# One 1024-column eviction for a unit instead of two of 512, and head tables behind the spectrum splits on GpSimd

## The chip, the cores and the metric

The kernel runs on the 8 cores of one Trainium2 chip, each on 8 of 64 images, with no exchange between them. The metric is the device time of the slowest core in microseconds (us). TensorE (PE) multiplies, ScalarE (ACT), VectorE (DVE) and GpSimd (POOL) work on elements, and SyncE (SP) issues the transfers.

## The reference

A Fourier tower, then two transformer layers over tokens. The change touches the tower alone:

```python
h = conv1x1(concat([x, grid]), p_w, p_b)          # 64 images, 64 x 64, 32 channels
for i in range(4):
    x1 = fourier_layer(h, fw[i])                  # rfft2, 12 x 12 modes at two corners, mixed, irfft2
    x1 = relu(conv1x1(x1, w1_w[i], w1_b[i]))
    x1 = conv1x1(x1, w2_w[i], w2_b[i])
    h = h + x1
h = conv1x1(relu(conv1x1(h, q1_w, q1_b)), q2_w, q2_b)   # 4 middle channels, then 1
# then two layers of: h += attention(layernorm(h)); h += experts(layernorm(h))
```

## The kernel before, in words

The tower never holds h as images. It keeps the low modes of h (`t.s_acc`) and adds each layer's contribution there, and it sums the head's first product over the layers (`t.acc`). A layer l of four runs on TensorE in this order, which is written out by hand:

1. For l above 0: two shares of the head product of the layer before (`fill(2)`), then `d_product` for three groups g: the x transform of the split y spectrum `t.gs`, into the PSUM places LEFT. ScalarE copies groups 0 and 2 to `t.d` (L857), VectorE group 1 (L967).
2. `lift` (L512) of the three groups: `t.d` by w2, into RIGHT. VectorE adds to `t.s_acc`. Then `transposes` (L523) with fills between, `mix` (L541) with the mode weights, `to_channels`, `w1_mix`, and the first `t_product`.
3. The unit loop, n from 0 to 7 (a unit is 4 of the 32 channels in two pairs of two). `u_product(l, n)` (L599) is the y inverse transform, 12 products of 512 columns into two PSUM places, one for each pair i. In every second unit `t_product` (L576) of the next two units follows. Then comes `g_product(l, n - 1)` (L615), 24 products of 48 columns, or in the last layer `q_product(l, n - 1)` (L637), 12 products. After the loop come g(7), or q(7).

Numbers are carried as a high and a low part in 16 bits. For a unit ScalarE writes `t.r[0]` = relu(u) (L891) and VectorE `t.r[1]` = relu(u) − high (L1023), each in two instructions, one for a pair and PSUM bank of 512 columns. ScalarE also copies T (L848, two banks in one instruction) and the g product (L901 to `g_full`, L903 for the last two units), VectorE takes T's low part (L958) and the last two units' (L1028). Units alternate between the banks U0, U1 and Q0, Q1 (G0, G1 in the last layer). `u_product` of unit n waits until `r_low` has freed the banks of n − 2.

Every engine runs its instructions in order and waits on semaphores. GpSimd's order is written out too. `q_split(l)` makes the head tables of layer l: three operations on 2048 columns (L341, L344, L346). `g_split(l)` splits the g products of six units out of a ring of two `g_full` buffers (L351, L353). `head_share(l)` adds the two halves of `t.q_sum` to `t.acc` (L359), each with a step of `acc_rdy`. `t.q_sum` is a view of `t.d`: so for l above 1 both engines that write `t.d` first wait for it, at lines 854 and 965:

```python
if l > 1:
    act.wait_ge(acc_rdy, 2 * l)
```

`acc_rdy` is 2 once the image part is in, 4 after `head_share(1)` and 6 after `head_share(2)`. `q_split(1)` is read by layer 2's fills, `q_split(2)` by layer 3's, `q_split(3)` by layer 3's unit loop. The tables of layer l overwrite those of l − 2, so `q_split(l)` waits until the product of layer l − 2 is done.

Of the kernel before, what the change touches and what calls it, by code (L numbers as in the profile page):

```python
# [14 lines left out]
OG, O4, Y32 = 8, 4, 32  # L15
OP, O2, KYP = 16, 2, 16
COLS = B * S
# [212 lines left out]
def build_program(nc, d, out):  # L230
    f32 = mybir.dt.float32
    ALU, ACT, X_AXIS = mybir.AluOpType, mybir.ActivationFunctionType, mybir.AxisListType.X
    with ExitStack() as ctx:
# [1 line left out]
        t = allocate(nc, ctx, d)  # L235
        c = t.c
        T = ctx.enter_context(nc.psum_tensor("bank_t", [128, 2 * COLS], f32))
        U0, U1, G0, G1, Q0, Q1 = (ctx.enter_context(nc.psum_tensor("bank_" + n, [128, COLS], f32)) for n in ("u0", "u1", "g0", "g1", "q0", "q1"))
        T0, T1 = T[:, 0:COLS], T[:, COLS:2 * COLS]
        LEFT, RIGHT = (T0, T1, U0[:]), (U1[:], G0[:], G1[:])  # L240
        W1_BANKS = (T0, U1[:], T1, G0[:])
        MIX = (RIGHT, LEFT, RIGHT)
        TB, UB, GB, QB = (T0, T1), (U0, U1), (G0, G1), (Q0, Q1)
        FULL = ((0, 1, 4, 6, 7), (0, 1, 2, 3))
        HID_BANKS, Y_BANKS = (T0, T1, U0[:]), (U1, G0, G1, Q1)
        UNITS = L * OG
        SUMS = 5

# [36 lines left out]
        def u_banks(l, n):  # L285

            if n % 2 == 0:
                return UB
            return QB if l < L - 1 else GB

        def experts_of(n):

# [2 lines left out]
        with nc.Block() as block:  # L295
# [33 lines left out]
            def _(pool):  # L329
# [18 lines left out]
                def g_split(l):  # L348
                    for n in range(GP):
                        pool.wait_ge(g_full, l * GP + n + 1)  # L350
                        P.tensor_copy(y_spectrum(t, 0, n), t.g_full[n % 2]).then_inc(gp_high, 1)  # L351
                        pool.wait_ge(gp_high, l * GP + n + 1)
                        P.tensor_tensor(y_spectrum(t, 1, n), t.g_full[n % 2], y_spectrum(t, 0, n), ALU.subtract).then_inc(gp_low, 1)  # L353
# [15 lines left out]
                for h in range(2):  # L369
# [2 lines left out]
                    pool.wait_ge(acc_img, h + 1)  # L372
                    P.tensor_tensor(v, v, t.g2[:, None, S * h:S * h + S].broadcast_to((128, B, S)), ALU.add).then_inc(acc_rdy, 1)

                q_split(2)
                g_split(1)
                head_share(1)
                q_split(3)
                g_split(2)
                head_share(2)  # L380


# [70 lines left out]
            def _(pe):  # L453
                mm, tr = nc.tensor.matmul, nc.tensor.transpose

                def keep_warm(count, bank=Q1):

                    for _ in range(count):
                        mm(bank[:], t.zeros[:].broadcast_to((128, 128)), t.zeros[:].broadcast_to((128, COLS)), start=True, stop=True)  # L459

                pe.wait_ge(warm, 1)
                keep_warm(WARM_START)
# [116 lines left out]
                def u_product(l, n):  # L579


                    pe.wait_ge(t_high, l * OG // 2 + n // 2 + 1)
                    if n == 1 and l == 0:

                        pe.wait_ge(grid_sb, 1)
                    elif n == 1 and l < L - 1:

                        pe.wait_ge(q_out, 2 * l)
                    elif n == 1:
                        pe.wait_ge(wvo_sb, 2)  # L590
                    for step, (a, b, k) in enumerate((a, b, k) for a, b in ((0, "h"), (0, "l"), (1, "h")) for k in range(2)):
                        if step == 4:
                            pe.wait_ge(t_low, l * OG // 2 + n // 2 + 1)
                        for i in range(2):
                            if step == 0 and n >= 2:

                                pe.wait_ge(r_low, 2 * (l * OG + n - 2) + i + 1)
                            own = slice(32 * (2 * (n % 2) + i), 32 * (2 * (n % 2) + i) + 32)
                            last = mm(u_banks(l, n)[i][:], c["inv_y_" + b][own, 128 * k:128 * k + 128], t.t1[a][own, n // 2 % 2, k], start=(step == 0), stop=(step == 5))  # L599
                            if step == 5:  # L600
                                last.then_inc(u_ps, 1)

                def g_product(l, n):

                    if n >= 2:

                        pe.wait_ge(g_full, l * GP + n - 1)
                    for i in range(2):
                        pe.wait_ge(r_high, 2 * (l * OG + n) + i + 1)
                        for q in range(BQ):  # L610
                            o = GB[n % 2][:, 96 * q:96 * q + 96].rearrange("p (m o) -> p m o", o=O4)[:, :, O2 * i:O2 * i + O2]
                            for a, b in ((0, "h"), (0, "l"), (1, "h")):
                                if a == 1 and q == 0:
                                    pe.wait_ge(r_low, 2 * (l * OG + n) + i + 1)
                                last = mm(o, t.r[a][:, n, i, 128 * q:128 * q + 128], c["fwd_y_" + b], start=(a == 0 and b == "h"), stop=(a == 1))  # L615
                    last.then_inc(g_ps, 1)

                def q_product(l, n, pairs=(0, 1)):

                    first, final = n == 0 and l < L - 1, n == OG - 1 and l != L - 2  # L620
                    last_unit = l * OG + n == UNITS - 1
                    if n == 0:
                        pe.wait_ge(q_rdy, 2 * l + 2)
                    if l == 0 and n == 0:
                        pe.wait_ge(head_w, 2)

                    pe.wait_ge(r_low, 2 * (l * OG + (n if l == L - 1 else OG - 1) + (0 if last_unit else 1)))
                    if last_unit:

                        pe.wait_ge(r_high, 2 * UNITS)  # L630
                    for i in pairs:
                        for step, (a, b) in enumerate(((0, 0), (0, 1), (1, 0))):
                            if last_unit and a == 1:
                                pe.wait_ge(r_low, 2 * (l * OG + n) + i + 1)
                            for h in range(2):
                                half = slice(64 * h, 64 * h + 64)
                                last = mm(QB[h][:], t.q[b][half, l % 2, 2 * n + i].rearrange("p m y -> p (m y)"), t.r[a][half, n, i],  # L637
                                          start=(first and i == 0 and step == 0), stop=(final and i == 1 and step == 2))
                    if 1 in pairs:
                        last.then_inc(q_ps, 1)  # L640
# [189 lines left out]
            def _(act):  # L830
# [11 lines left out]
                def t_high_part(l, p):  # L842
                    n = l * OG // 2 + p
                    act.wait_ge(t_ps, n + 1)
                    if n >= 2:

                        act.wait_ge(u_ps, 4 * (n - 2) + 4)
                    A(t.t1[0][:, n % 2].rearrange("p k (b x) -> p k b x", x=S), T[:].rearrange("p (b k x) -> p k b x", k=2, x=S), cp).then_inc(t_high, 1)  # L848

                for l in range(L):  # L850
# [28 lines left out]
                    if 0 < l < L - 1:  # L879

                        act.wait_ge(q_ps, l * OG)
                        for h in range(2):
                            A(t.q_sum[:, h], QB[h][:], cp).then_inc(q_out, 1)
                    for n in range(OG + 1):
                        if n < OG:
                            for h in range(2):
                                act.wait_ge(u_ps, 2 * (l * OG + n) + h + 1)
                                if l > 0 and h == 0:

                                    act.wait_ge(q_ps, (l - 1) * OG + n + 1)  # L890
                                A(t.r[0][:, n, h], u_banks(l, n)[h][:], ACT.Relu).then_inc(r_high, 1)  # L891
                        if n % 2 == 0 and n // 2 + 1 < OG // 2:
                            t_high_part(l, n // 2 + 1)
                        if n >= 1 and l < L - 1:
                            act.wait_ge(g_ps, l * OG + n)
                            g = GB[(n - 1) % 2][:, 0:BQ * 96].rearrange("p (n o) -> p n o", o=O4)
                            if n - 1 < GP:
                                if n >= 3:

                                    act.wait_ge(gp_low, l * GP + n - 2)  # L900
                                A(t.g_full[(n - 1) % 2], g, cp, scale=GS_SCALE / G_SCALE).then_inc(g_full, 1)  # L901
                            else:
                                A(y_spectrum(t, 0, n - 1), g, cp, scale=GS_SCALE / G_SCALE).then_inc(g_high, 1)  # L903
# [44 lines left out]
            def _(dve):  # L948
# [12 lines left out]
                for l in range(L):  # L961
# [56 lines left out]
                        V.tensor_tensor(t.wvo_l[0:64], G0[0:64, 0:D], t.wvo_h[0:64], ALU.subtract).then_inc(wvo_sb, 1)  # L1018
                    for n in range(OG + 1):
                        if n < OG:  # L1020
                            for h in range(2):
                                dve.wait_ge(r_high, 2 * (l * OG + n) + h + 1)
                                V.scalar_tensor_tensor(t.r[1][:, n, h], u_banks(l, n)[h][:], 0.0, t.r[0][:, n, h], ALU.max, ALU.subtract).then_inc(r_low, 1)  # L1023
                        if n % 2 == 0 and n // 2 + 1 < OG // 2:
                            t_low_part(l, n // 2 + 1)
                        if n - 1 >= GP and l < L - 1:
# [302 lines left out]
```

## Time and profile before

| | us |
|---|---|
| median of 3 runs | 285.37 (284.67 to 285.55) |
| profiled execution, time | 287.88 |
| its span on the slowest core | 285.9 |
| spans of the 8 cores | 278.2 to 285.9 |
| busy: PE, DVE, ACT, POOL | 271.3, 166.3, 127.2, 111.4 |

The span runs from the first to the last instruction of a core. Busy time of PE counts matmuls whose ends are modelled, so overlapping ones make it look dense. Granted clock is the share of full speed that TensorE's clock was given: 1.00 is 2.4 GHz and 0.50 is 1.2 GHz.

### The profile page before, as it was taken

The page shows a single profiled execution, that of the slowest core. Times are in us where ns is not written, and L with a number is a line of the kernel's source. Part 1 is how long each engine was busy: PE and PEld are TensorE (multiplying, and loading weights), DVE is VectorE, ACT ScalarE, POOL GpSimd, SP SyncE. Part 2 cuts the span into 40 slices and gives each one's busy share as a digit, 9 for nine tenths or more (in the row PEclk, how much of TensorE's full clock was granted, in tenths as well). Part 3 has the DMA queues.
Part 4 walks back from the last instruction along what each step waited for, and adds up shares of the span by engine and source line. Part 5 has one row for each costly group of instructions (what it writes and reads, how often), then busy time and mean ns, then how long its engine had stood idle before and what let it go on. Part 6 is the DMA issues. An engine that isn't in the chain of part 4 may idle for free.

```text
span 285.9 us, 7252 instructions; the slowest of 8 cores (278.2 to 285.9 us)
## 1 busy us (share of the span) xinstructions
PE 271.3 (95%) x3115; PEld 183.3 (64%) x3115; DVE 166.3 (58%) x371; ACT 127.2 (44%) x241; POOL 111.4 (39%) x95
## 2 busy tenths in 40 slices
PE   8999899999999999999999989999999988999892
PEld 4779855668876565779846648797544345466452
DVE  5072658755446567372556673537375476787784
ACT  2042657742346568241648661445254441370240
POOL 5000069699400699300009999930000012173113
PEclk9999999999999999999999999999999989799999
DMA  6999700000180000000710000000000000000000
GB/s 142 318 289 357 224 1 2 3 2 2 37 284 14 2 2 2 2 0 2 236 59 1 3 2 3 2 2 0 2 0 2 0 0 2 0 3 0 0 2 18
DMA packets 3365, 14.50 MB, mean 51 GB/s; under 512 B 905, under 2 KB 1094, under 8 KB 3206
## 3 DMA queue, kind: packets, MB, share of 16 engines
q1 hardware_dynamic: 3248, 13.94, 15.5%
q8 instruction: 25, 0.41, 0.6%
q10 hardware_dynamic: 86, 0.09, 0.1%
q14 instruction: 6, 0.05, 0.1%
HBM read 13.91 MB, written 0.13 MB: 49 GB/s over the span
## 4 chain that ended last, share of the span: by engine, by line
PE 76%; DVE 13%; POOL 4%; ACT 3%; issue 2%; DMA 1%; DVEq 0%; ACTq 0%; POOLq 0%
PE bank_q L637 14%; DVE y_split L1005 6%; PE bank_u L599 6%; PE bank_q L459 5%; PE bank_g L541 5%; PE bank_q L599 4%; PE bank_u L541 4%; PE bank_t L576 4%; PE bank_g L615 3%; PE bank_g L512 3%; PE bank_t L541 3%; PE bank_t L650 2%; PE bank_g L599 2%; DVE r_l L1023 2%; PE bank_u L512 2%
## 5 line engine op out<-in xcount | busy, mean ns | idle before, releaser
L341 POOL TENSOR_TENSOR q_full<-pack_rest,q_w_spread 128x2048 f32<-128x2048 f32 x4 | 14.8, 3710 | 87.3 <-PE bank_q L637 53.9
L1023 DVE SCALAR_TENSOR_TENSOR r_l<-bank_u,r_h 128x512 f16<-128x512 f32 x32 | 20.6, 686 | 22.7 <-ACT r_h L891 22.6
L409 POOL TENSOR_TENSOR s_block_diagonal<-s_block_diagonal,minus_half 128x2 f32<-128x2 f32 x8 | 5.6, 696 | 58.3 <-DVE s_block_diagonal L1071 58.3
L459 PE MATMUL bank_q<-zeros 128*128 128x512 f16 x75 | 25.3, 472 | 0.9 <-DVE zeros L950 0.9
L637 PE MATMUL bank_q<-r_h,q_h 64*128 64x512 f16 x128 | 25.8, 380 | 0.0
L637 PE MATMUL bank_q<-r_l,q_h 64*128 64x512 f16 x128 | 25.5, 376 | 0.0
L637 PE MATMUL bank_q<-r_h,q_l 64*128 64x512 f16 x128 | 25.5, 376 | 0.0
L891 ACT ACTIVATE r_h<-bank_u 128x512 f16<-128x512 f32 x32 | 17.4, 595 | 15.7 <-PE bank_u L599 15.7
L958 DVE TENSOR_TENSOR t_l<-bank_t,t_h 128x1024 f16<-128x1024 f32 x16 | 19.6, 1225 | 7.4 <-ACT t_h L848 5.7
L615 PEld LDWEIGHTS bank_g<-pack_half,r_h 128*128 128x128 f16 x384 | 16.1, 96 | 6.8 <-issue 3.8
L576 PEld LDWEIGHTS bank_t<-pack_half,y_split 112*128 112x128 f16 x256 | 14.4, 98 | 8.8 <-issue 6.4
L615 PE MATMUL bank_g<-pack_half,r_l 128*128 128x48 f16 x192 | 17.7, 183 | 1.8 <-DVE r_l L1023 1.3
L576 PE MATMUL bank_t<-pack_half,y_split 112*128 112x128 f16 x256 | 17.9, 220 | 1.4 <-DVE y_split L1005 1.4
L615 PE MATMUL bank_g<-pack_half,r_h 128*128 128x48 f16 x384 | 18.9, 183 | 0.2
L848 ACT ACTIVATE t_h<-bank_t 128x1024 f16<-128x1024 f32 x16 | 16.4, 1026 | 5.6 <-PE bank_t L576 5.6
L353 POOL TENSOR_TENSOR gs_l<-mode_products,gs_h 128x384 f16<-128x384 f32 x18 | 18.0, 1000 | 1.4
L1023 DVE SCALAR_TENSOR_TENSOR r_l<-bank_q,r_h 128x512 f16<-128x512 f32 x24 | 15.4, 683 | 4.2 <-ACT r_h L891 4.2
L615 PEld LDWEIGHTS bank_g<-pack_half,r_l 128*128 128x128 f16 x192 | 15.0, 96 | 2.6 <-DVE r_l L1023 2.5
L599 PE MATMUL bank_u<-t_h,pack_half 32*128 32x512 f16 x128 | 16.6, 377 | 0.0
L346 POOL TENSOR_TENSOR q_l<-q_full,q_h 128x2048 f16<-128x2048 f32 x4 | 16.3, 4080 | 0.3
L863 ACT ACTIVATE s_block_diagonal<-bank_t 32x384 f32<-32x384 f32 x16 | 7.7, 481 | 18.8 <-PE bank_t L523 18.6
L541 PE MATMUL bank_g<-mode_weights,s_block_diagonal 128*64 128x64 f32 x256 | 15.9, 279 | 0.0
(268 smaller groups left out, 621.8 us busy)
## 6 DMA issues: line engine op xcount, KB each, us to landing
mode_weights<-in_w_modes SPq DMA_DIRECT2D x12, 768.0 KB, 7.9
mode_weights<-in_split SPq DMA_DIRECT2D x1, 2024.0 KB, 11.2
pack_rest<-in_rest SPq DMA_DIRECT2D x1, 831.5 KB, 13.9
head_acc<-in_x_head SPq DMA_DIRECT2D x4, 128.0 KB, 12.3
pack_half<-in_half SPq DMA_DIRECT2D x1, 312.0 KB, 13.8
pack_token<-in_token SPq DMA_DIRECT2D x1, 298.0 KB, 17.4
pack_fwd<-in_fwd SPq DMA_DIRECT2D x1, 160.0 KB, 2.9
pack_first<-in_first SPq DMA_DIRECT2D x1, 134.0 KB, 3.1
```

The lines of the kernel that those rows point to most:

```text
L353: P.tensor_tensor(y_spectrum(t, 1, n), t.g_full[n % 2], y_spectrum(t, 0, n), ALU.subtract).then_inc(gp_low, 1)
L459: mm(bank[:], t.zeros[:].broadcast_to((128, 128)), t.zeros[:].broadcast_to((128, COLS)), start=True, stop=True)
L541: last = mm(o[:, :, j], t.s_bd[:, g, j, :, 2 * x3 + p], t.modes[l % 2][:, g, j, 2 * x3 + p], start=True, stop=True)
L576: last = mm(T[:, 128 * b:128 * b + 128], t.ys[0:112, b, 8 * p:8 * p + 8].rearrange("p a n -> p (a n)"), c["inv_x_h" if i == 0 else "inv_x_ ...
L599: last = mm(u_banks(l, n)[i][:], c["inv_y_" + b][own, 128 * k:128 * k + 128], t.t1[a][own, n // 2 % 2, k], start=(step == 0), stop=(step = ...
L615: last = mm(o, t.r[a][:, n, i, 128 * q:128 * q + 128], c["fwd_y_" + b], start=(a == 0 and b == "h"), stop=(a == 1))
L637: last = mm(QB[h][:], t.q[b][half, l % 2, 2 * n + i].rearrange("p m y -> p (m y)"), t.r[a][half, n, i], start=(first and i == 0 and step = ...
L848: A(t.t1[0][:, n % 2].rearrange("p k (b x) -> p k b x", x=S), T[:].rearrange("p (b k x) -> p k b x", k=2, x=S), cp).then_inc(t_high, 1)
L891: A(t.r[0][:, n, h], u_banks(l, n)[h][:], ACT.Relu).then_inc(r_high, 1)
L958: V.tensor_tensor(t.t1[1][:, n % 2].rearrange("p k (b x) -> p k b x", x=S), T[:].rearrange("p (b k x) -> p k b x", k=2, x=S), t.t1[0][:, n ...
L1005: V.tensor_tensor(t.ys[LO:LO + ROW, b, :, 0:KY], W1_BANKS[b // 2][64 * (b % 2):64 * (b % 2) + ROW, 0:C * KY].rearrange("p (a n) -> p a n", ...
L1023: V.scalar_tensor_tensor(t.r[1][:, n, h], u_banks(l, n)[h][:], 0.0, t.r[0][:, n, h], ALU.max, ALU.subtract).then_inc(r_low, 1)
```

## The change

Four two-bank PSUM tensors T, U, G and Q take the place of T and six one-bank ones; the banks and their use stay. `u_product` steps `u_ps` once for a unit instead of once for each pair, ScalarE and VectorE each write a unit's part by one instruction of 1024 columns, and the waits on `r_high` and `r_low` count units. GpSimd runs `g_split(1)` ahead of `q_split(2)`, and `g_split(2)` ahead of `q_split(3)`; each head share still follows the tables.

```diff
@@ gpsimd
+                g_split(1)
                 q_split(2)
-                g_split(1)
                 head_share(1)
+                g_split(2)
                 q_split(3)
-                g_split(2)
                 head_share(2)
@@ u_product
                         for i in range(2):
-                            if step == 0 and n >= 2:
-                                pe.wait_ge(r_low, 2 * (l * OG + n - 2) + i + 1)
+                            if step == 0 and i == 0 and n >= 2:
+                                pe.wait_ge(r_low, l * OG + n - 1)
...
-                            last = mm(u_banks(l, n)[i][:], c["inv_y_" + b][own, 128 * k:128 * k + 128], ...)
-                            if step == 5:
-                                last.then_inc(u_ps, 1)
+                            last = mm(u_banks(l, n)[:, COLS * i:COLS * i + COLS], c["inv_y_" + b][own, 128 * k:128 * k + 128], ...)
+                    last.then_inc(u_ps, 1)
@@ g_product
+                    pe.wait_ge(r_high, l * OG + n + 1)
                     for i in range(2):
-                        pe.wait_ge(r_high, 2 * (l * OG + n) + i + 1)
                         for q in range(BQ):
...
                             for a, b in ((0, "h"), (0, "l"), (1, "h")):
-                                if a == 1 and q == 0:
-                                    pe.wait_ge(r_low, 2 * (l * OG + n) + i + 1)
+                                if a == 1 and q == 0 and i == 0:
+                                    pe.wait_ge(r_low, l * OG + n + 1)
@@ q_product
-                    pe.wait_ge(r_low, 2 * (l * OG + (n if l == L - 1 else OG - 1) + (0 if last_unit else 1)))
+                    pe.wait_ge(r_low, l * OG + (n if l == L - 1 else OG - 1) + (0 if last_unit else 1))
                     if last_unit:
-                        pe.wait_ge(r_high, 2 * UNITS)
+                        pe.wait_ge(r_high, UNITS)
...
                             if last_unit and a == 1:
-                                pe.wait_ge(r_low, 2 * (l * OG + n) + i + 1)
+                                pe.wait_ge(r_low, UNITS)
@@ scalar, unit loop
-                            for h in range(2):
-                                act.wait_ge(u_ps, 2 * (l * OG + n) + h + 1)
-                                if l > 0 and h == 0:
-                                    act.wait_ge(q_ps, (l - 1) * OG + n + 1)
-                                A(t.r[0][:, n, h], u_banks(l, n)[h][:], ACT.Relu).then_inc(r_high, 1)
+                            act.wait_ge(u_ps, l * OG + n + 1)
+                            if l > 0:
+                                act.wait_ge(q_ps, (l - 1) * OG + n + 1)
+                            A(t.r[0][:, n].rearrange("p i n -> p (i n)"), u_banks(l, n)[:], ACT.Relu).then_inc(r_high, 1)
@@ vector, unit loop
-                            for h in range(2):
-                                dve.wait_ge(r_high, 2 * (l * OG + n) + h + 1)
-                                V.scalar_tensor_tensor(t.r[1][:, n, h], u_banks(l, n)[h][:], 0.0, t.r[0][:, n, h], ALU.max, ALU.subtract).then_inc(r_low, 1)
+                            dve.wait_ge(r_high, l * OG + n + 1)
+                            V.scalar_tensor_tensor(t.r[1][:, n].rearrange("p i n -> p (i n)"), u_banks(l, n)[:], 0.0, t.r[0][:, n].rearrange("p i n -> p (i n)"),
+                                                   ALU.max, ALU.subtract).then_inc(r_low, 1)
```

## Rows read from the trace of the kernel before

**Rows 1.** The cores: span and mean granted clock of core 6.

```profile
core 6: 285.9 us, clock 0.986
```

**Rows 2.** Windows: unit loops of layers 1, 2, 0: length, busy of engines, clock, DMA.

```profile
95.22:115.89 20.67, 20.05 (x336) 12.14 (x338) 14.20 (x20) 15.14 (x28) 19.82 (x17) 1.00 0.01 2
...
149.83:170.84 21.01, 20.26 (x338) 12.13 (x340) 14.25 (x20) 15.18 (x28) 20.10 (x17) 1.00 0.01 3
40.70:61.36 20.66, 20.04 (x338) 12.17 (x340) 15.08 (x22) 14.19 (x26) 17.28 (x16) 1.00 0.01 3
```

**Rows 3.** Timeline of GpSimd: start, us, what, idle before.

```profile
58.97 1.00 POOL L353 TENSOR_TENSOR gs_l<-mode_products,gs_h 128x384 f16<-128x384 f32 x1
59.93 3.71 POOL L341 TENSOR_TENSOR q_full<-pack_rest,q_w_spread 128x2048 f32<-128x2048 f32 x1
...
69.72 1.04 POOL L371 TENSOR_TENSOR head_acc<-head_acc,w_image 128x512 f32<-128x512 f32 x1
...
95.37 3.71 POOL L341 TENSOR_TENSOR q_full<-pack_rest,q_w_spread 128x2048 f32<-128x2048 f32 x1 [20.91 <-PE bank_q L637]
...
114.45 2.50 POOL L359 TENSOR_TENSOR head_acc<-head_acc,d_spectrum 128x512 f32<-128x512 f32 x2
...
169.15 2.50 POOL L359 TENSOR_TENSOR head_acc<-head_acc,d_spectrum 128x512 f32<-128x512 f32 x2
```

**Rows 4.** Timeline of ScalarE and TensorE from layer 1 to 2, and 2 to 3.

```profile
118.58 0.49 ACT L857 ACTIVATE d_spectrum<-bank_t 128x384 f32<-128x384 f32 x1 [2.10 <-PE bank_t L650]
...
120.36 0.42 PE L512 MATMUL bank_u<-pack_rest,d_spectrum 128*96 128x128 f32 x2
...
121.45 1.91 PE L512 MATMUL bank_g<-pack_rest,d_spectrum 128*96 128x128 f32 x16
...
127.24 1.02 PE L541 MATMUL bank_u<-mode_weights,s_block_diagonal 128*64 128x64 f32 x14
...
175.24 0.42 PE L512 MATMUL bank_u<-pack_rest,d_spectrum 128*96 128x128 f32 x2
```

**Rows 5.** Timeline of ScalarE and VectorE in the last unit of layer 1.

```profile
113.56 1.08 ACT L891 ACTIVATE r_h<-bank_q 128x512 f16<-128x512 f32 x2 [0.72 <-PE bank_q L599]
...
114.19 1.29 DVE L1023 SCALAR_TENSOR_TENSOR r_l<-bank_q,r_h 128x512 f16<-128x512 f32 x2 [0.90 <-ACT r_h L891]
```

**Rows 6.** Groups: busy us, mean ns of one, idle before and its releaser.

```profile
L958 DVE TENSOR_TENSOR t_l<-bank_t,t_h 128x1024 f16<-128x1024 f32 x16 | 19.6, 1225 | 7.4 <-ACT t_h L848 5.7
L848 ACT ACTIVATE t_h<-bank_t 128x1024 f16<-128x1024 f32 x16 | 16.4, 1026 | 5.6 <-PE bank_t L576 5.6
L901 ACT ACTIVATE mode_products<-bank_g 128x384 f32<-128x384 f32 x18 | 9.1, 503 | 3.4 <-POOL gs_l L353 3.4
L409 POOL TENSOR_TENSOR s_block_diagonal<-s_block_diagonal,minus_half 128x2 f32<-128x2 f32 x8 | 5.6, 696 | 58.3 <-DVE s_block_diagonal L1071 58.3
```

**Rows 7.** The chain that ended last: ends of the unit loops of layers 0, 3.

```profile
54.72 0.71 PE bank_g L615 x24
...
56.82 0.71 PE bank_g L615 x24
...
227.55 2.75 PE bank_q L637 x24
```

**Rows 8.** Windows behind the tower; the clock is the number after POOL's busy time.

```profile
230.00:232.00 2.00, 0.95 (x10) 0.69 (x7) 1.41 (x4) 1.22 (x4) 0.00 (x0) 1.00 0.00 0
232.00:234.00 2.00, 2.00 (x15) 1.52 (x15) 1.37 (x7) 1.67 (x3) 0.13 (x1) 0.83 0.00 0
234.00:236.00 2.00, 2.00 (x6) 0.71 (x5) 1.73 (x9) 0.00 (x0) 1.27 (x2) 0.50 0.00 0
```

**Rows 9.** Timeline of TensorE at the kernel's start.

```profile
12.47 3.62 PE L512 MATMUL bank_g<-pack_lift,d_spectrum 36*96 36x128 f32 x16
...
16.71 1.06 PE L459 MATMUL bank_q<-zeros 128*128 128x512 f16 x2
...
19.83 1.18 PE L541 MATMUL bank_u<-mode_weights,s_block_diagonal 128*64 128x64 f32 x16
```

More of the change, by code:

```diff
@@ L237, in build_program @@
         T = ctx.enter_context(nc.psum_tensor("bank_t", [128, 2 * COLS], f32))
[L238 to L241, printed above, removed]
+        U, G, Q = (ctx.enter_context(nc.psum_tensor("bank_" + n, [128, 2 * COLS], f32)) for n in "ugq")
+        (T0, T1), (U0, U1), (G0, G1), (Q0, Q1) = ((x[:, 0:COLS], x[:, COLS:2 * COLS]) for x in (T, U, G, Q))
+        LEFT, RIGHT = (T0, T1, U0), (U1, G0, G1)
+        W1_BANKS = (T0, U1, T1, G0)
         MIX = (RIGHT, LEFT, RIGHT)
@@ L244, in build_program @@
         FULL = ((0, 1, 4, 6, 7), (0, 1, 2, 3))
-        HID_BANKS, Y_BANKS = (T0, T1, U0[:]), (U1, G0, G1, Q1)
+        HID_BANKS, Y_BANKS = (T0, T1, U0), (U1, G0, G1, Q1)
         UNITS = L * OG
@@ L287, in u_banks @@
             if n % 2 == 0:
-                return UB
-            return QB if l < L - 1 else GB
+                return U
+            return Q if l < L - 1 else G
         def experts_of(n):
@@ L458, in keep_warm @@
                     for _ in range(count):
-                        mm(bank[:], t.zeros[:].broadcast_to((128, 128)), t.zeros[:].broadcast_to((128, COLS)), start=True, stop=True)
+                        mm(bank, t.zeros[:].broadcast_to((128, 128)), t.zeros[:].broadcast_to((128, COLS)), start=True, stop=True)
                 pe.wait_ge(warm, 1)
@@ L594, in u_product @@
                         for i in range(2):
-                            if step == 0 and n >= 2:
-                                pe.wait_ge(r_low, 2 * (l * OG + n - 2) + i + 1)
+                            if step == 0 and i == 0 and n >= 2:
+                                pe.wait_ge(r_low, l * OG + n - 1)
                             own = slice(32 * (2 * (n % 2) + i), 32 * (2 * (n % 2) + i) + 32)
-                            last = mm(u_banks(l, n)[i][:], c["inv_y_" + b][own, 128 * k:128 * k + 128], t.t1[a][own, n // 2 % 2, k], start=(step == 0), stop=(step == 5))
-                            if step == 5:
-                                last.then_inc(u_ps, 1)
+                            last = mm(u_banks(l, n)[:, COLS * i:COLS * i + COLS], c["inv_y_" + b][own, 128 * k:128 * k + 128], t.t1[a][own, n // 2 % 2, k], start=(step == 0), stop=(step == 5))
+                    last.then_inc(u_ps, 1)
                 def g_product(l, n):
@@ L633, in q_product @@
                             if last_unit and a == 1:
-                                pe.wait_ge(r_low, 2 * (l * OG + n) + i + 1)
+                                pe.wait_ge(r_low, UNITS)
                             for h in range(2):
                                 half = slice(64 * h, 64 * h + 64)
-                                last = mm(QB[h][:], t.q[b][half, l % 2, 2 * n + i].rearrange("p m y -> p (m y)"), t.r[a][half, n, i],
+                                last = mm(QB[h], t.q[b][half, l % 2, 2 * n + i].rearrange("p m y -> p (m y)"), t.r[a][half, n, i],
                                           start=(first and i == 0 and step == 0), stop=(final and i == 1 and step == 2))
@@ L845, in t_high_part @@
                     if n >= 2:
-                        act.wait_ge(u_ps, 4 * (n - 2) + 4)
+                        act.wait_ge(u_ps, 2 * (n - 1))
                     A(t.t1[0][:, n % 2].rearrange("p k (b x) -> p k b x", x=S), T[:].rearrange("p (b k x) -> p k b x", k=2, x=S), cp).then_inc(t_high, 1)
@@ L882, in _ @@
                         for h in range(2):
-                            A(t.q_sum[:, h], QB[h][:], cp).then_inc(q_out, 1)
+                            A(t.q_sum[:, h], QB[h], cp).then_inc(q_out, 1)
                     for n in range(OG + 1):
                         if n < OG:
-                            for h in range(2):
-                                act.wait_ge(u_ps, 2 * (l * OG + n) + h + 1)
-                                if l > 0 and h == 0:
-                                    act.wait_ge(q_ps, (l - 1) * OG + n + 1)
-                                A(t.r[0][:, n, h], u_banks(l, n)[h][:], ACT.Relu).then_inc(r_high, 1)
+                            act.wait_ge(u_ps, l * OG + n + 1)
+                            if l > 0:
+                                act.wait_ge(q_ps, (l - 1) * OG + n + 1)
+                            A(t.r[0][:, n].rearrange("p i n -> p (i n)"), u_banks(l, n)[:], ACT.Relu).then_inc(r_high, 1)
                         if n % 2 == 0 and n // 2 + 1 < OG // 2:
```

## The prediction, made before the changed kernel ran

> **What bounds the kernel now.** I read the cores first: core 6 is the slowest, 285.9 us, and the page and every row below are of it [rows 1]. Then the stretches: in the unit loop of a layer TensorE is busy 20.05 of 20.67 us in layer 1, 20.04 of 20.66 in layer 0 and 20.26 of 21.01 in layer 2, while ScalarE and VectorE are busy some 14 to 15 us [rows 2]. So the loop is TensorE's own; both other engines have room in it, and the 0.6 us that TensorE idles lies at the end of the loop, where the last unit has nothing behind it. Layer 2 is 0.35 us longer than layers 0 and 1.
>
> Then GpSimd in order of time [rows 3]. In layer 0 its last g split starts at 58.97, and the head tables of layer 1 follow at once: from 59.93 to 69.72, 9.8 us. In layer 1 the tables of layer 2 start at 95.37, with the first unit, so the g splits come late and catch up; they are through at 114.45 and the head share (two adds, 2.50 us) runs until 116.95. In layer 2 the same share starts at 169.15. What is to be seen is the deadline behind it: ScalarE and VectorE wait, at lines 854 and 965 (`acc_rdy` at 2*l), for both adds of the share before they copy d, because `q_sum` lies in `t.d`. ScalarE's first d copy is at 118.58 and TensorE's lift at 120.36 [rows 4]. Today the share is done 1.6 us before the first copy and costs nothing.
>
> **The change part by part.** (a) GpSimd's order. No work is added; 9.8 us of tables move from ahead of the g splits of layers 1 and 2 to between those splits and the head share.
>
> What it frees: in layer 1 the loop without the block would take what layer 0 takes, 20.66 against 20.67: nothing. In layer 2 it is 21.01, so 0.35 us come back. I count that within the layer's sum below.
>
> What it delays, layer 1 to 2. Freed, the splits do not finish earlier: layer 0's last low split starts 58.97−40.70 = 18.27 us after the first unit product and ends at 19.2; at 95.22 plus 19.2 that is 114.4, the 114.45 of today, since the last unit's own product and ScalarE's copy set it. Then tables 9.8, share 2.5: 126.75. ScalarE's d copy takes 0.49 [rows 4] and about 0.1 is hand-over, so the lift that started at 120.36 starts at 127.35: +7.0 us. Nothing can fill this: TensorE is in order, and behind the d products stand the three lifts. The shift is against the layer's own start, so whatever the last unit loses in layer 1 lies inside it.
>
> Layer 2 to 3: splits through at 149.83+19.2 = 169.05, tables and share to 181.35, copy and hand-over to 181.95, against the lift at 175.24 today: +6.7 us, with the 0.35 us that comes back already in it. GpSimd's remaining work (memsets, token weight splits) has time to spare: before its L409 operations of the token stage it idles 58.3 us in all [rows 6]; the tables are in time for their readers: q_split(2) for layer 3's fills, q_split(3) for layer 3's second unit; both are done before those stages start.
>
> (b) The two-bank evictions. Today a unit is two ScalarE copies of 512 columns, 1.08 us together, and two VectorE ones, 1.29 together, the first of which starts when the first half is there; from ScalarE's start to VectorE's end it is 115.48−113.56 = 1.92 us [rows 5]. One of 1024 columns is not in the trace in this form; the nearest are the T evictions, which read two banks: 1.026 us on ScalarE and 1.225 on VectorE [rows 6]. Bounds: not under these, not over the pair (1.08 and 1.29). I take 1.02 and 1.22. That saves 0.06 us of ScalarE and 0.07 of VectorE in a unit, and neither sets the time of the loop, so I count no gain. But nothing overlaps any more: 1.02+0.05+1.22 = 2.29, so the low part is there 0.37 us later.
>
> The Trainium skill, page "VectorE: DVE Perf Modes", section on the TRN2 errata, gives VectorE 120 cycles beside one a column for a PSUM source, so halving the instructions would save 0.125 us in a unit; the pair row shows that 0.07 is what there is to save, as two of them overlap. By either figure the sum stays, as VectorE isn't the bound there.
>
> Within the loop, g of unit n−1 comes after u of unit n and, in every second unit, t. Between the end of u(n) and the start of g(n) there are 1.40 (u), 0.65 (g) and mostly 1.0 (t), 3.05 us, against 2.3 needed: hidden. Where t is missing, at the end, it is not: u(5) ends at 54.72, g(5) starts at 56.82 [rows 7], the new low part is there at 54.72+0.03+2.29 = 57.04, so g(5) loses about 0.2 us. After u(7) all is open: today g(7) has 10 of its 24 products left when the second low part comes (the first half and the two high ones of the second are done); afterwards only 2 products can go ahead of the low part and 22 are left, at 0.71/24 = 0.03 each [rows 7]. So 0.37 + 12×0.03 = 0.7 us. Together 0.9 us in layer 0. In layers 1 and 2 the same 0.9 only shortens the idle time in front of the lift, now set by GpSimd: 0. In layer 3 q of unit 6 covers most: the last 24 products, q(6) and q(7), take 2.75 us from 227.55 [rows 7], 0.115 each. After 16 of them, at 229.4, q(7) wants the low part, which is now there at 227.55+2.35 = 229.9: 0.5 us. The fewer semaphore steps on TensorE are of no measurable cost.
>
> (c) The clock. In (a) TensorE idles about 6 us, twice. Today's longest such gap behind full work is 1.05 us (230 to 232), and the granted clock fell to 0.83 and 0.50 behind it, half being 1.2 GHz, while TensorE was already working again [rows 8]. The other anchor is the start of the kernel: the same 16 lift products took 3.62 us there and 1.91 in layer 2, though the granted clock is given as 1.00, so by their length they ran at the lower level, and the mix at 19.83 is the first at full length [rows 4, 9]. The price of a cold restart lies between nothing and this: from the second lift to the mix layer 0 takes 19.83−12.47 = 7.36 us; exchanging its four products of zeros (2×1.06) for the 24 fill products of layer 2 at half speed (2×2.75) gives 10.7, against 127.24−121.45 = 5.8, and the first lift (1.1) doubles too: +6.0 us for each stall. I take the clock to be low through the lifts and the first transposes, which is the nearest to the start's rows, and to rise in the dense fill behind them: the lifts and the first transposes last 3.1 us or so (1.1 + 1.9 and a little) and double, +3.1 us for each stall, 6.2 in all.
>
> The Trainium skill, page "TensorE: Matmul & The Clock Gate", section "The HAM clock gate", says that an idle TensorE falls to half its clock and gets it back only through sustained work. The row of 1.05 us agrees with the fall; no row has an idle time of 6 us. By that rule the loss is certain; by the rows alone it could be nothing.
>
> **The sum.** 0.9 (layer 0's end) + 7.0 + 6.7 (the two waits for the head share) + 0.5 (last unit) = 15.1 us; with 6.2 of clock 21.3 us. The profiled execution took 287.88 us, its span 285.9 and 1.98 around it; it stands 0.9% above the median, 285.37. So 309.2 us for such an execution and 285.4+21.3 = **306.7 us** for the median.
>
> **The rivals.**
> *The clock holds, or comes back at once.* For it: the clock was 1.00 over all unit loops with their small gaps. Against it: a gap of 1.05 us was enough once. Then 285.4+15.1 = 300.5 us.
> *The clock stays low until the mix*, as at the start. Then 15.1+12.0 = 27.1: 312.5 us. Against it: two dense fills stand ahead of the mix.
> *Faster: the block is what counts.* GpSimd's tables ahead of the splits make ScalarE's g copy, L901, wait 3.4 us for `gs_l` in all [rows 6], and if the loop were paced by that rather than by TensorE, the new order would give them back: 282.0 us. It decides only if tables and share, 12.3 us, fit ahead of the lift; today there are 120.36−114.45 = 5.9 us. The busy share of TensorE in those loops speaks against the gain and GpSimd's rows against the fit.
> *The change does nothing measurable*: the share would have to be early in spite of the tables, and the ends of the loops covered: 285.4 us. Nothing in the rows speaks for it.
> *The longer hand-over shows in every unit*, not in the last alone: if ScalarE's t copy (1.03 us) comes to stand ahead of the high part, the margin of 3.05−2.29 = 0.76 us is short by 0.27, in 28 units (all but the last of each layer): 7.6 us, 314.3 in all. ScalarE's copies of a unit start as soon as u is through, which speaks against it.
>
> **How the numbers follow.** A clock low for a part of the restart 0.57, the clock holds 0.12, low until the mix 0.14, units exposed 0.08, faster 0.05, nothing 0.04. The likeliest gives 306.7; its own range is 303 to 310. The range of 8 in 10 takes in the clock's two ends with a little of the waits' uncertainty below (1.5 us): 299 to 314. Faster by over 0.3% (about what a measurement of this kernel can tell from no change) 0.05, within it 0.04, slower 0.91.
>
> **What would show it.** The head adds of line 359 start about 9.8 us after the last g split, at 124 instead of 114; ScalarE's d copy L857 waits for GpSimd's `head_acc`; TensorE idles about 6 us before the lift of layers 2 and 3; the granted clock falls to 0.5 there and the 16 lift products take over 3 us instead of 1.91. The unit loops of layers 0 to 2 last 21.6, and in them L891 and L1023 show 1.02 and 1.22 us for 1024 columns, 32 each. Wrong would be: lifts that start within 2 us of today's, or a share that runs ahead of the tables.

## The result, and the profile after

The changed kernel takes 306.06 us (median of 4 runs, 304.47 to 306.25), against 285.46 for the kernel before in the same job (284.67 to 286.98). The ratio is 1.0702, 95% interval 1.0645 to 1.0759: slower, by 20.6 us. The profiled execution took 304.47 us, its span is 302.7 on core 5; the other cores lie between 299.5 and 302.6. All rows of after are of core 5, but for those of the groups view, which are of core 2 (302.6 us). Some executions of a kernel fall into a slower state of the chip: the ratios here and below go by the others alone, while the times in microseconds with their ranges take in every execution.

Windows of the stretches from the first unit to the lift and from the lift to the mix, in layers 1 and 2, and of layer 0's unit loop, with the columns of [rows 2]:

```profile
93.89:125.98 32.09, 26.15 (x421) 16.16 (x420) 14.75 (x14) 16.04 (x23) 21.10 (x17) 0.94 0.01 2
...
125.98:135.99 10.01, 10.01 (x64) 7.88 (x64) 4.82 (x9) 2.91 (x7) 0.00 (x0) 0.69 0.00 0
...
158.50:190.57 32.07, 26.21 (x420) 16.25 (x420) 14.75 (x14) 16.04 (x23) 21.49 (x21) 0.94 0.01 2
190.57:199.06 8.49, 8.49 (x64) 6.47 (x64) 4.82 (x9) 2.92 (x7) 8.17 (x6) 0.82 0.00 0
38.35:59.97 21.62, 20.03 (x338) 12.15 (x340) 14.39 (x14) 13.93 (x18) 18.47 (x16) 1.00 0.01 3
```

Layer 0's loop is 21.62 us against 20.66 [rows 2], with the same 20.0 us of TensorE's work in it. From the first unit to the lift it is 32.1 us in layers 1 and 2, where it was 25.1 and 25.4 (95.22 and 149.83 to the lifts of [rows 4]; the windows of both kernels start 0.07 us behind the first product). From there to the mix, 6.88 us before (120.36 to 127.24), it is 10.01 and 8.49 (these windows end 0.07 us behind the mix's first start), with TensorE busy all the time at a lower granted clock.

Timelines of GpSimd, ScalarE and TensorE from layer 1 to layer 2, against [rows 3, 4, 5]:

```profile
113.14 3.71 POOL L341 TENSOR_TENSOR q_full<-pack_rest,q_w_spread 128x2048 f32<-128x2048 f32 x1
116.92 1.89 POOL L344 CAST q_h<-q_full 128x2048 f16<-128x2048 f32 x1
118.89 4.08 POOL L346 TENSOR_TENSOR q_l<-q_full,q_h 128x2048 f16<-128x2048 f32 x1
122.93 2.48 POOL L359 TENSOR_TENSOR head_acc<-head_acc,d_spectrum 128x512 f32<-128x512 f32 x2
...
112.45 1.02 ACT L889 ACTIVATE r_h<-bank_q 128x1024 f16<-128x1024 f32 x1 [0.91 <-PE bank_q L599]
...
125.44 0.49 ACT L856 ACTIVATE d_spectrum<-bank_t 128x384 f32<-128x384 f32 x1 [9.28 <-POOL head_acc L359]
...
113.51 1.23 DVE L1020 SCALAR_TENSOR_TENSOR r_l<-bank_q,r_h 128x1024 f16<-128x1024 f32 x1 [1.18 <-ACT r_h L889]
...
125.98 0.74 PE L512 MATMUL bank_u<-pack_rest,d_spectrum 128*96 128x128 f32 x2 [4.35 <-ACT d_spectrum L856]
...
128.11 3.62 PE L512 MATMUL bank_g<-pack_rest,d_spectrum 128*96 128x128 f32 x16
```

The whole chain stands in these rows: the tables run from the last split to 122.93, the share behind them to 125.41, ScalarE is idle for 9.28 us until the share lets its d copy go, and TensorE waits 4.35 us for the d copy. The 16 lift products then take 3.62 us instead of 1.91 [rows 4], the same as in the kernel's start [rows 9].

Windows of two microseconds around it; the granted clock is the number after GpSimd's busy time:

```profile
112.00:114.00 2.00, 1.33 (x30) 0.80 (x26) 0.82 (x2) 1.41 (x2) 1.92 (x3) 1.00 0.00 0
114.00:116.00 2.00, 1.21 (x26) 0.88 (x28) 1.20 (x2) 0.34 (x1) 2.00 (x1) 0.80 0.00 0
116.00:118.00 2.00, 2.00 (x12) 0.56 (x8) 0.56 (x1) 0.16 (x1) 1.94 (x2) 0.50 0.00 0
118.00:120.00 2.00, 2.00 (x40) 1.77 (x39) 0.00 (x0) 0.00 (x0) 1.92 (x2) 0.85 0.00 0
...
122.00:124.00 2.00, 0.00 (x0) 0.00 (x0) 0.00 (x0) 0.00 (x0) 2.00 (x2) 1.00 0.00 0
124.00:126.00 2.00, 0.02 (x1) 0.02 (x1) 0.56 (x1) 0.56 (x2) 1.41 (x2) 0.86 0.00 0
126.00:128.00 2.00, 2.00 (x10) 2.00 (x11) 0.00 (x0) 0.31 (x1) 0.00 (x0) 0.50 0.00 0
128.00:130.00 2.00, 2.00 (x11) 2.00 (x10) 0.68 (x1) 0.00 (x0) 0.00 (x0) 0.50 0.00 0
130.00:132.00 2.00, 2.00 (x12) 2.00 (x11) 0.91 (x2) 0.00 (x0) 0.00 (x0) 0.50 0.00 0
```

There are two falls of the clock. The second is the one that was looked for: behind the idle time, through the lifts. The first was not: it comes after the end of the unit loop, where TensorE idles 1.46 us (0.67 and 0.79 us not busy in the first two windows), and it makes the fill products behind it run at 1.2 GHz. That is why the wait in front of the lift is 4.35 us and not 6: half-speed work fills part of it. The other cores show the same. Over the eight cores and layers 1 and 2 the clock fell after 11 of the 16 loop ends, and there the wait is 4.28 to 4.37 us; after the other five it is 5.88 us.

The one-bank pairs and their 1024-column successors in the groups view, against [rows 6]:

```profile
L1020 DVE SCALAR_TENSOR_TENSOR r_l<-bank_u,r_h 128x1024 f16<-128x1024 f32 x16 | 19.6, 1225 | 25.0 <-ACT r_h L889 25.0
...
L889 ACT ACTIVATE r_h<-bank_u 128x1024 f16<-128x1024 f32 x16 | 16.4, 1023 | 18.5 <-PE bank_u L599 18.5
```

They take 1023 and 1225 ns, as the T evictions do.

Where the time went, stage by stage, from the starts of TensorE's first products in the timelines of the two profiled executions (core 6 before, core 5 after; first unit, lift, mix, head product):

| stage | before | after | more |
|---|---|---|---|
| start to layer 0's units | 40.63 | 38.28 | −2.35 |
| layer 0's units to layer 1's | 54.52 | 55.55 | +1.03 |
| layer 1's units to lift, to mix, to layer 2's units | 25.21, 6.88, 22.51 | 32.15, 9.94, 22.51 | +6.94, +3.06, 0 |
| layer 2's units to lift, to mix, to layer 3's units | 25.49, 6.88, 22.76 | 32.14, 8.42, 22.76 | +6.65, +1.54, 0 |
| layer 3's units to the head product | 26.46 | 27.29 | +0.83 |
| head product to the end | 54.56 | 53.66 | −0.90 |

The sum is +16.8, the difference of the spans. The four stages between the first unit and the head product give +20.05; the first stage differs from core to core in both kernels, 33.7 to 40.6 us on the eight cores before and 34.7 to 38.3 after, and goes with TensorE's speed at the start: the first 16 lift products take 3.62 us on core 6 before and 1.91 us on core 5 after.

### The profile page after: what moved, and what is told of

Same layout as the page of the kernel before. It is cut to its first block, busy times and chain, and to the rows that moved or that the text cites. A ratio compares the mean times of both kernels' runs of the same rounds, so it can differ in the third digit from the quotient of the medians.

```text
span 302.6 us, 7188 instructions; the slowest of 8 cores (299.5 to 302.7 us)
## 1 busy us (share of the span) xinstructions
PE 275.8 (91%) x3115; PEld 187.0 (62%) x3115; DVE 163.8 (54%) x339; ACT 126.1 (42%) x209; POOL 111.7 (37%) x95
## 4 chain that ended last, share of the span: by engine, by line
PE 71%; DVE 13%; POOL 8%; issue 4%; ACT 4%; DVEq 0%; POOLq 0%
PE bank_q L636 12%; PE bank_u L599 6%; DVE y_split L1003 5%; PE bank_g L541 5%; PE bank_q L599 5%; PE bank_t L576 4%; PE bank_u L541 4%; PE bank_q L459 4%; PE bank_g L614 4%; PE bank_g L512 3%; POOL q_full L341 2%; PE bank_t L541 2%; PE bank_u L512 2%; DVE r_l L1020 2%; PE bank_g L599 2%
## 5 line engine op out<-in xcount | busy, mean ns | idle before, releaser
L351 POOL CAST gs_h<-mode_products 128x384 f16<-128x384 f32 x18 | 9.1, 504 | 77.0 <-ACT mode_products L899 77.0
L1020 DVE SCALAR_TENSOR_TENSOR r_l<-bank_u,r_h 128x1024 f16<-128x1024 f32 x16 | 19.6, 1225 | 25.0 <-ACT r_h L889 25.0
L636 PE MATMUL bank_q<-r_l,q_h 64*128 64x512 f16 x128 | 26.6, 392 | 0.5 <-DVE r_l L1020 0.5
L636 PE MATMUL bank_q<-r_h,q_h 64*128 64x512 f16 x128 | 26.7, 395 | 0.1
L636 PE MATMUL bank_q<-r_h,q_l 64*128 64x512 f16 x128 | 26.6, 392 | 0.0
L459 PE MATMUL bank_q<-zeros 128*128 128x512 f16 x75 | 23.3, 440 | 0.9 <-DVE zeros L948 0.9
L889 ACT ACTIVATE r_h<-bank_u 128x1024 f16<-128x1024 f32 x16 | 16.4, 1023 | 18.5 <-PE bank_u L599 18.5
L1020 DVE SCALAR_TENSOR_TENSOR r_l<-bank_q,r_h 128x1024 f16<-128x1024 f32 x12 | 14.7, 1224 | 7.5 <-ACT r_h L889 7.4
L847 ACT ACTIVATE t_h<-bank_t 128x1024 f16<-128x1024 f32 x16 | 16.4, 1024 | 5.3 <-PE bank_t L576 5.3
```

The source lines that it names most:

```text
L459: mm(bank, t.zeros[:].broadcast_to((128, 128)), t.zeros[:].broadcast_to((128, COLS)), start=True, stop=True)
L636: last = mm(QB[h], t.q[b][half, l % 2, 2 * n + i].rearrange("p m y -> p (m y)"), t.r[a][half, n, i], start=(first and i == 0 and step == 0 ...
L889: A(t.r[0][:, n].rearrange("p i n -> p (i n)"), u_banks(l, n)[:], ACT.Relu).then_inc(r_high, 1)
L1020: V.scalar_tensor_tensor(t.r[1][:, n].rearrange("p i n -> p (i n)"), u_banks(l, n)[:], 0.0, t.r[0][:, n].rearrange("p i n -> p (i n)"), AL ...
```

## The experiments

The ratios are to the kernel before, timed in the same job; by 285.46 us each is put into microseconds as well, since the median of before drifted from 285.5 to 286.9 between jobs.

**GpSimd's order alone**, units in one-bank pairs:

```diff
+                g_split(1)
                 q_split(2)
-                g_split(1)
                 head_share(1)
+                g_split(2)
                 q_split(3)
-                g_split(2)
                 head_share(2)
```

> The kernel before with GpSimd's order of the changed kernel alone; the units stay in two 512-column instructions. If the moved tables are the cost (theory): lifts of layers 2 and 3 start 6.7 to 7.0 us later against their layer's start, TensorE idles some 6 us there and the clock is at half in the lifts: 302 to 305 us. If the two-bank evictions carry a large part of the 20 us (rival): under 298 us.

Measured: 305.14 us (304.23 to 306.0), ratio 1.0645 (1.0572 to 1.0719), 303.9 us. The timeline of its TensorE:

```profile
127.02 0.74 PE L512 MATMUL bank_u<-pack_rest,d_spectrum 128*96 128x128 f32 x2 [6.81 <-ACT d_spectrum L857]
```

The wait is 6.81 us here, and the lift stands 32.10 us after the layer's first unit (94.92). So the order carries nearly the whole of the change. The theory stands and the rival falls.

**The two-bank evictions alone** (the changed kernel with the order of before):

```diff
-                g_split(1)
                 q_split(2)
+                g_split(1)
                 head_share(1)
-                g_split(2)
                 q_split(3)
+                g_split(2)
                 head_share(2)
```

> The changed kernel with GpSimd's order of before: the two-bank evictions alone. By the prediction's steps 0.9 us at the end of each of layers 0 to 2 and 0.5 in the last: 285.5+3.2 = 288.7 us. Rival: the longer idle time of TensorE at those ends (1.46 us in the changed kernel) lowers the clock, as after layers 1 and 2 of the changed kernel, where the fill behind it ran at half clock; now nothing absorbs that and each end costs 1.5 to 2 us more: 291 to 294 us.

Measured: 291.92 us (291.63 to 294.68), ratio 1.0214 (1.0143 to 1.0284), 291.6 us. That is the rival's number: the prediction's own steps would give 288.7, below the interval's lower end (289.5). In its profile the clock falls after 12 of the 24 loop ends of layers 0 to 2 (eight cores). Together with the order, 18.4 and 6.1 us would add up to 24.5, and the change costs 20.0 by its ratio; what is lost at the ends of the loops of layers 1 and 2 disappears in the wait for the share.

**Share first**: the changed kernel with the share ahead of the tables.

```diff
                 g_split(1)
-                q_split(2)
                 head_share(1)
+                q_split(2)
                 g_split(2)
-                q_split(3)
                 head_share(2)
+                q_split(3)
```

> The changed kernel with the head share directly behind the g splits and the tables behind the share. The wait for the share vanishes: as the two-bank evictions alone less 0.35 us of layer 2, 288.4 us, or 291 to 293.5 if the ends of the unit loops lower the clock. If something else than the place of the share costs the 20 us: over 300.

Measured: 291.89 us (291.03 to 292.83), ratio 1.0192 (1.0131 to 1.0252), 290.9 us. Swapping the share with the tables takes 14.6 us off (305.5 by the changed kernel's ratio). Windows of core 0, at the end of layer 1's unit loop:

```profile
112.00:114.00 2.00, 1.10 (x28) 0.80 (x26) 0.82 (x2) 1.41 (x2) 2.00 (x2) 1.00 0.02 4
114.00:116.00 2.00, 1.44 (x28) 0.98 (x30) 1.12 (x3) 0.49 (x1) 2.00 (x3) 0.91 0.00 0
116.00:118.00 2.00, 2.00 (x15) 0.78 (x12) 0.41 (x1) 0.00 (x0) 2.00 (x1) 0.50 0.00 0
118.00:120.00 2.00, 2.00 (x39) 2.00 (x37) 0.00 (x0) 0.48 (x1) 1.94 (x2) 0.74 0.00 0
```

TensorE is idle 1.46 us of the first four and its clock falls behind that. The price shows in the lengths on this core: from layer 0's first unit to layer 1's 55.49 us without a fall, and from layer 1's to layer 2's 57.08 with one, so 1.6 us. The windows of all eight cores show it after 10 of the 24 loop ends of layers 0 to 2, and it costs 1.4 to 1.6 us each time.

**Share first with one-bank pairs** (the kernel before with this order of GpSimd):

> The kernel before with GpSimd's order: g splits, head share, tables. The block of layer 2's splits goes (0.35 us) and nothing is added: 285.1 us, not to be told from before. If the tables ahead of the splits cost more than the trace shows (the rival that ends faster): 282 us.

Measured: 286.24 us (284.1 to 286.68, 10 runs), ratio 0.9983 (0.9948 to 1.0019), 285.0 us. By its profile, from the first unit of layer 2 to that of layer 3 it takes 54.77 us instead of 55.13, the 0.35 us that the tables had cost; in the time this can't be told from nothing. The rival that ends faster (282) falls.

**q_sum in memory of its own**, GpSimd's order as changed:

```diff
-    t.q_sum = t.d[:].rearrange("p g n -> p (g n)")[:, 0:2 * COLS].rearrange("p (h n) -> p h n", h=2)
+    t.q_sum = sb("q_sum", [128, 2, COLS])
@@ scalar and vector, head of layer l
-                        if l > 1:
-                            act.wait_ge(acc_rdy, 2 * l)
@@ scalar, ahead of the q_sum copies
                         act.wait_ge(q_ps, l * OG)
+                        if l > 1:
+                            act.wait_ge(acc_rdy, 2 * l)
```

> The changed kernel, GpSimd's order untouched, but q_sum in memory of its own instead of in t.d, so that the d copies no longer wait for the head share; ScalarE's next q_sum copy waits for it instead, a whole layer later. If that wait alone is the cost of the order (theory): as the version with the share first, 291.9 us. If the tables cost by where they run (a shared port, the later token weights): near 305.

Measured: 292.04 us (291.02 to 293.8), ratio 1.021 (1.0129 to 1.0291), 291.5 us. GpSimd and ScalarE on its slowest core:

```profile
122.02 2.49 POOL L359 TENSOR_TENSOR head_acc<-head_acc,q_sum 128x512 f32<-128x512 f32 x2
...
118.78 0.49 ACT L853 ACTIVATE d_spectrum<-bank_t 128x384 f32<-128x384 f32 x1 [3.65 <-PE bank_t L649]
```

The share is as late as in the changed kernel, and the d copy runs 3.2 us ahead of it: a late share costs nothing once nobody waits. So it is the wait through the shared memory, not the place of the tables.

**Zeros in the wait**: the changed kernel with TensorE kept busy.

```diff
                         for g in range(KYG):
                             d_product(l, g)
+                        if l > 1:
+                            keep_warm(16, G1)
```

> The changed kernel with 16 products of zeros (3.5 us at full clock) between the last d product and the first lift of layers 2 and 3, where TensorE idles 3.7 to 4.4 us. The waits stay. If the clock costs what the lengths of lift to mix say (10.01 and 8.49 us against 6.88): 4.7 us less, 301.4. If the slow lifts come from something else: 306.

Measured: 304.94 us (300.85 to 305.73), ratio 1.0563 (1.0449 to 1.0677), 301.5 us. The ratio hits 301.4, but its interval reaches that of the changed kernel: inconclusive by itself. It is repeated below with more zeros, and in both places.

**The last unit in halves**: share first, with seven units of a layer in one instruction and the eighth in two of 512 columns, with steps and waits of their own.

```diff
+        def parts(n):
+            return ((0, 1),) if n < OG - 1 else ((0,), (1,))
@@ scalar, and likewise vector
-                            act.wait_ge(u_ps, l * OG + n + 1)
-                            A(t.r[0][:, n].rearrange(...), u_banks(l, n)[:], ACT.Relu).then_inc(r_high, 1)
+                            for h, p in enumerate(parts(n)):
+                                act.wait_ge(u_ps, l * RS + n + h + 1)
+                                A(t.r[0][:, n, p[0]:p[-1] + 1].rearrange(...), u_banks(l, n)[:, COLS * p[0]:COLS * p[-1] + COLS], ACT.Relu).then_inc(r_high, 1)
```

> Share first, and the last unit of each layer again in two instructions of 512 columns, the other seven in one of 1024. If the 5.9 us of the two-bank evictions lie at the loops' ends (theory): they all but vanish, 0.25 us each at g of unit 5 stays, 286.5 us. If the seven other units lose too: 289 or more.

Measured: 286.25 us (284.19 to 288.57, 10 runs), ratio 0.9998 (0.9951 to 1.0044), 285.4 us. The loop of layer 1 and its end, windows of core 3:

```profile
95.41:116.30 20.89, 20.15 (x338) 12.19 (x336) 13.61 (x13) 15.07 (x21) 10.55 (x14) 1.00 0.01 3
...
114.00:116.00 2.00, 1.39 (x38) 1.09 (x38) 1.34 (x3) 1.47 (x3) 2.00 (x3) 1.00 0.01 4
```

The clock stays at 1.00, here and after all 24 loop ends of the eight cores. Nearly all that the two-bank evictions cost came from the one unit that has nothing behind it. What stays is in line with the 0.25 us expected for g of unit 5: with the same order of GpSimd, layer 0 and layer 1 take 54.8 to 54.9 us from first unit to first unit against 54.5 to 54.6 with one-bank pairs, layer 2 0.3 us more as well, and layer 3 0.14 us more up to the head product. That is 1.0 us in all, which the time, known to some 1.3 us, can't tell from nothing. Nothing is gained by the other seven either: VectorE's busy time in the loop falls from 14.20 us [rows 2] to 13.61, and the loop is no shorter.

**Zeros at the end**: share first, all units in one instruction, four products of zeros into the free T bank.

```diff
                     if l < L - 1:
+                        keep_warm(4, T0)
                         g_product(l, OG - 1)
```

> Share first with all units in one instruction, and 4 products of zeros (0.86 us) into the free T bank ahead of g of the last unit of layers 0 to 2, where TensorE idles 1.46 us. The hand-over keeps its length. If the clock's falls at those ends cost 1.55 us each, one or two in a run (theory): 1.5 to 3 us less than share first, 289 to 290.4. If the falls cost nothing: 291.9.

Measured: 290.74 us (288.17 to 291.2), ratio 1.0133 (1.006 to 1.0206), 289.3 us. The hand-over is as long as without the zeros (55.5 us from layer to layer) and the clock holds after all 24 ends. The 1.6 us less than share first is what was expected, but the intervals of the two ratios overlap; that the falls are gone is shown by the windows, and what they cost by the lengths of layers with and without one.

**Zeros in both places**: the changed kernel, with 4 zeros at the loops' ends and 24 in the wait.

> The changed kernel with 4 products of zeros ahead of the last g product of layers 0 to 2 and 24 (5.2 us) between the last d product and the first lift of layers 2 and 3. All waits stay and the clock should hold through the tower. If the prediction's sum without the clock stands: 285.4+0.95+7.0+6.7+0.8 = 300.9 us, and lift to mix takes 6.9 us in both layers. If the waits alone make up the 20 us: 305.

Measured: 302.11 us (301.93 to 302.73), ratio 1.0548 (1.0484 to 1.0613), 301.1 us. Timeline of TensorE on core 6:

```profile
122.07 5.41 PE L460 MATMUL bank_g<-zeros 128*128 128x512 f16 x24
128.12 0.46 PE L513 MATMUL bank_u<-pack_rest,d_spectrum 128*96 128x128 f32 x2 [0.64 <-ACT d_spectrum L860]
...
129.24 1.91 PE L513 MATMUL bank_g<-pack_rest,d_spectrum 128*96 128x128 f32 x16
...
135.03 1.14 PE L542 MATMUL bank_u<-mode_weights,s_block_diagonal 128*64 128x64 f32 x16
```

The 16 lift products take 1.91 us again and lift to mix 6.91. At full clock TensorE's wait is 5.41 + 0.64 us, the 6 of the prediction. By stages this kernel is +1.02, +6.97, +6.69 and +0.82 over the kernel before in layers 0 to 3: 15.5 us of waits, and the 4.4 us to the changed kernel's ratio are the clock. By the intervals of the two ratios this price is uncertain by some 2.5 us; the lengths of lift to mix, further below, give the same 4.4 without them.

**The order alone, with zeros** (24 in the wait):

> GpSimd's order of the changed kernel alone, one-bank units, with 24 products of zeros between the last d product and the first lift of layers 2 and 3. If the order costs 7.0+6.7 us of waits and the rest of its 19.7 us is the clock: 299.2 us, lift to mix 6.9 us. If the clock isn't the rest: 305.

Measured: 300.39 us (298.62 to 300.92), ratio 1.0474 (1.0413 to 1.0535), 299.0 us. The order costs 13.5 us by its waits and 4.9 by the clock; lift to mix is 6.91 us.

## Why the prediction was right, and where it was not

The forecast was 306.7 us, the measurement 306.06. Its sum step by step:

The waits for the share, +7.0 and +6.7: +6.94 and +6.65. This step was exact, since it was a sum of operations whose lengths don't change. The experiments on the order and on the memory of q_sum show its cause.

The end of layer 0, +0.9: +1.03. The evictions at 1.02 and 1.22 us were right.

The last unit, +0.5: +0.83. The size was off. The restart of q(7), 2.36 us behind u(7), is the sum's; but q(7) of the kernel before asks for the low part at 229.25 rather than 229.4, which makes 0.67, and the rest is lost earlier in the loop, where the chain has products of q(0) and u(7) at 1.47 and 1.42 us instead of 1.40.

The clock, 3.1 for each stall: 3.06 and 1.54 on core 5. Over the eight cores lift to mix is longer by 2.4 us on average in layer 2's stage and 2.0 in layer 3's, 4.4 in all against 6.2. The mechanism was right and the size too large: in 12 of the 16 stalls the clock rose within the 16 lift products and not behind them: they take 2.3 to 3.4 us there, and the full 3.62 in the other four. By the Trainium skill's rule on the page "TensorE: Matmul & The Clock Gate", section "The HAM clock gate", the loss was certain; the runs with zeros in the wait agree, with 4.4 and 4.9 us less.

The step that failed is "in layers 1 and 2 the same 0.9 only shortens the idle time: 0", and with it "TensorE idles about 6 us". The end of the loop does more than last longer: its idle time of 1.46 us lowers the clock, on seven of eight cores in layer 1 and on four in layer 2, which the sum had reserved for the long stall. Where this happens the idle time before the lift is 4.3 us and not 6. In the changed kernel it costs nothing, as the half-speed fill lies inside the wait; where nothing absorbs it, it nearly doubles the price of the two-bank evictions, from the 3.2 us of the prediction's steps (3.7 by the stages of that run without a fall) to 6.1. In layer 0, where nothing absorbs it either, one core of eight had such a fall (core 1, 56.95 us from layer to layer instead of 55.55), not the slowest. The right total hid that.

The rivals: the clock holding throughout (300.5) is what the zeros in both places give, 301.1; it is not what happens. The faster end (282) is refuted by the order with the share first, 285.0. Exposed units (314.3) are refuted by the last unit in halves. The clock staying low until the mix (312.5) did not happen either: on core 5 the mix starts at 135.92, and the fill products before it, from 132.31 on, take 0.38 us for two as at full clock, against 0.63 behind the first fall. That the change does nothing (285.4) is refuted by the measured time.

For the profiled execution 309.2 us was forecast and it was 304.47: of the 4.7 us, 2.35 are the start, which this core runs faster than core 6 did before, 0.9 the token stage, 1.6 the clock behind the stalls and 0.2 the time around the span, less 0.4 of the sum's smaller terms.

No version beats the kernel before: share first with one-bank pairs and with the last unit in halves both measure the same.

## What to carry to other kernels

Ask of a moved step who waits for what stands behind it, not only what it stood ahead of: 9.8 us of work was moved off a path on which it cost 0.35 us and onto a wait that had 1.6 us to spare, through a buffer that shares memory with another. Fewer and longer instructions saved nothing here, where neither ScalarE nor VectorE is the bound, and they lengthened the hand-over, the way of the last unit from TensorE through ScalarE and VectorE back to TensorE; so keep the last piece before a hand-over that nothing covers small. A hand-over that idles TensorE for a microsecond and a half can cost as much again through its clock, which a row of busy shares doesn't show.

## What the runs showed that was not expected

TensorE's clock did not fall after any of 72 loop ends with about 0.6 us of idle time (the kernel before, the share first with one-bank pairs, the last unit in halves; eight cores and three layers each), and fell to half after 10 of 24 with 1.46 us (share first), for 1.4 to 1.6 us of time each. The three other kernels with 1.46 us agree: 12 of 24 in the changed kernel, 12 with the two-bank evictions alone, 13 with q_sum in memory of its own. Which end it is differs from core to core in the same execution, so a single core's profile may miss it. Four products of zeros in the 1.46 us kept the clock up after all 24.
